# Two-layer graph attention: TensorE's score products issued for two items ahead of every second slot

## The diff under test

At the head of an even slot TensorE makes the scores of items n and n + 1, one after the other; at the head of an odd slot it makes none. `scores` itself, its waits, the buffers and the programs of the other engines stay as they are.

```diff
             def frame(fr):
                 for n in range(fr.slots):
-                    if fr.cur:
+                    if fr.cur and n % 2 == 0:
                         scores(fr, n)
+                        scores(fr, n + 1)
                     for piece in range(PIECES):
                         item, off = before(n, SLOT_SUM + piece)
                         if item % CHUNK == 0 and fr.has(off) and (fr.cur or off == -1) and item < ITEMS:
```

## The computation

```python
q = (x @ Wq.T).reshape(B, N, 12, 32)          # k the same; v with a bias
a = jnp.einsum('bnhd,bmhd->bhnm', q, k) * 384 ** -0.5 + bias[:, None]
a = jax.nn.softmax(a, axis=-1)                # bias = 2 * adj in layer 0, adj in layer 1
o = jnp.einsum('bhnm,bmhd->bnhd', a, v).reshape(B, N, 384)
x = _layernorm(x + o @ Wo.T + bo)
```

## The kernel as it stood

| what | value |
| --- | --- |
| time, median of 3 runs | 4136.19 us |
| span of the profiled execution | 4134.1 us |
| TensorE matmul (PE) busy | 4064.5 us, 98% |
| TensorE weight load (PEld) busy | 2701.2 us, 65% |
| VectorE (DVE) busy | 3279.0 us, 79% |
| ScalarE (ACT) busy | 2962.9 us, 72% |
| GpSimd (POOL) busy | 857.9 us, 21% |
| chain that ended last | PE 97%, ACT 1%, issue 1%, DVE 1% |
| mean granted TensorE clock | 0.995 of full speed |

### One profiled run, no edit

How to read it: one execution, slowest core, us unless ns; L and a number is a source line. 1 busy time by engine, 2 the same in 40 slices (tenths; PEclk the granted TensorE clock), 3 DMA queues, 4 the chain that set the end, 5 groups by cost and what they waited for, 6 DMA issues and landing times.

```text
span 4134.1 us, 91629 instructions
## 1 busy us (share of the span) xinstructions
PE 4064.5 (98%) x31104; PEld 2701.2 (65%) x31104; DVE 3279.0 (79%) x5636; ACT 2962.9 (72%) x5313; POOL 857.9 (21%) x1873
## 2 busy tenths in 40 slices
PE   6999999999999999999999999999999999999998
PEld 3666666666666666666666666666666666666665
DVE  3787878878788787887878888787887888878786
ACT  3776867767677676867768677686776867768675
POOL 1122122221122212222211222121222122211222
PEclk8999999999999999999999999999999999999999
DMA  4332333424234242333423333243332334323331
GB/s 127 85 111 74 105 93 105 120 68 110 81 103 120 69 113 81 102 112 83 119 68 102 105 91 111 74 113 95 94 109 72 107 95 108 110 74 99 94 78 37
DMA packets 268419, 394.55 MB, mean 95 GB/s; under 512 B 61200, under 2 KB 147344, under 8 KB 267920
## 3 DMA queue, kind: packets, MB, share of 16 engines
q1 hardware_dynamic: 259216, 362.07, 32.7%
q0 software_dynamic: 8704, 26.22, 1.8%
HBM read 161.56 MB, written 25.17 MB: 45 GB/s over the span
## 4 chain that ended last, share of the span: by engine, by line
PE 97%; ACT 1%; issue 1%; DVE 1%; SPq 0%; DMA 0%; POOL 0%; DVEq 0%; ACTq 0%; POOLq 0%
PE ps_turn L531 34%; PE ps_out L552 19%; PE ps_scores L519 17%; PE ps_shared L462 12%; PE ps_shared L494 6%; PE ps_shared L482 6%; PE ps_out L503 2%; PE ps_shared L472 1%; SPq L326 0%; ACT probs L631 0%; DMA x_in<-in_x 0%; DVE probs_turned L710 0%; ACT x_turned L614 0%; DMA w_even<-in_weights 0%; ACT probs_turned L640 0%
## 5 line engine op out<-in xcount | busy, mean ns | idle before, releaser
L687 DVE CUSTOM_DVE_ANT_0 probs<-ps_scores,adj_sb,factors 128x1024 f32<-128x1024 f32 x1536 | 1966.7, 1280 | 145.8 <-PE ps_scores L519 116.3
L631 ACT ACTIVATE probs<-probs,neg_max 128x1024 f32<-128x1024 f32 x1536 | 1760.0, 1146 | 116.8 <-DVE neg_max L687 113.4
L531 PEld LDWEIGHTS ps_turn<-ident,probs 128*128 128x128 f32 x12288 | 1385.6, 141 | 537.9 <-issue 378.1
L531 PE MATMUL ps_turn<-ident,probs 128*128 128x128 f32 x12288 | 1628.7, 275 | 9.1 <-ACT probs_turned L640 3.8
L640 ACT ACTIVATE probs_turned<-ps_turn 128x512 f32<-128x512 f32 x1536 | 917.7, 597 | 856.3 <-PE ps_turn L531 840.7
L710 DVE COPY probs_turned<-ps_turn 128x512 f32<-128x512 f32 x1536 | 1055.1, 687 | 463.4 <-PE ps_turn L531 448.5
L519 PE MATMUL ps_scores<-k_stack,q_stack 128*128 128x512 f32 x3072 | 1201.4, 472 | 18.9 <-issue 10.6
L552 PE MATMUL ps_out<-probs_turned,values 128*32 128x256 f32 x12288 | 821.6, 385 | 0.8 <-ACT probs_turned L640 0.8
L519 PEld LDWEIGHTS ps_scores<-k_stack,q_stack 128*128 128x128 f32 x3072 | 498.9, 191 | 166.7 <-issue 81.0
L552 PEld LDWEIGHTS ps_out<-probs_turned,values 128*32 128x32 f32 x12288 | 321.2, 109 | 412.2 <-issue 247.0
L333 POOL TENSOR_TENSOR part_lo<-part_lo,part_hi 128x512 f32<-128x512 f32 x188 | 241.8, 1286 | 1446.4 <-ACT part_hi L610 1274.5
(11 more groups left out here) (39 smaller groups left out, 1603.3 us busy)
## 6 DMA issues: line engine op xcount, KB each, us to landing
adj_sb<-in_adj SPq DMA_DIRECT2D x64, 1024.0 KB, 5.2
k_stack<-part_hi SPq DMA_DIRECT2D x768, 64.0 KB, 2.0
k_stack<-part_lo SPq DMA_DIRECT2D x768, 64.0 KB, 2.0
q_stack<-part_hi SPq DMA_DIRECT2D x760, 64.0 KB, 2.0
q_stack<-part_lo SPq DMA_DIRECT2D x760, 64.0 KB, 2.0
out<-res POOLq DMA_DIRECT2D x126, 192.0 KB, 2.5
x_in<-out SPq DMA_DIRECT2D x66, 192.0 KB, 3.4
x_in<-in_x SPq DMA_DIRECT2D x64, 192.0 KB, 3.3
```

What stands on the lines that cost most here:

```text
L531: last = nc.tensor.transpose(ps_turn[:, half, P * k:P * (k + 1)], probs[:, n % RING, HALF * half + P * k:HALF * half + P * (k + 1)], ident[:])
L631: nc.scalar.activation(probs[:, n % RING, :], probs[:, n % RING, :], ACT.Exp, bias=neg_max[:, c % 2, col:col + 1], scale=-1.0, accum_out=r ...
L687: nc.vector.tensor_tensor_reduce(out=probs[:, n % RING, :], in0=ps_scores[:, n % 2, :], in1=adj_sb[:, qt, :], scale=consts[:, fr.odd, 0:1] ...
```

## Forecast, written ahead of the run

The prediction took TensorE, busy for 98% of the span, to bound the kernel. It summed 4136 + 85 for waits in the loop - 30 for back-to-back scores to about 4190 us, range 4115 to 4265 us.

## Measured

Slower: a run takes 2.4% more time than it did.

The changed kernel takes 4233.74 us (median of four runs, 4232.05 to 4235.28) against 4135.92 us for the kernel before (median of its three runs above and one more, 4131.06 us): 97.8 us more, a ratio of 1.024 with a 95% interval of 1.0226 to 1.0255. Over the 16 frames that is 6.1 us each.

The account below looks back on a forecast made before the run.

Parts of the forecast that it names:

- a loop of waits over two slots: From scores of item n + 1 through VectorE's move and shift to scores of n + 3: about 85 us lost.
- the loop just fits in the plainest slots: In slots without VectorE statistics between move and shift, the loop takes 4.9 us against TensorE's own 4.98 us.
- the waits come from VectorE alone: TensorE waits only for VectorE's late shift, 0.3 to 0.8 us in about ten pairs a frame; no ScalarE wait counted.
- back-to-back scores save about 30 us: Two score products in a row on TensorE save 0.1 us in 20 pairs of a frame, about 30 us.
- it might end near 4085 us: Strongest opposing case: doubled scores give back about 80 us against 30 us of waits; chance of faster 0.2.

Follow-up runs that it names:

- the best variant: Changed kernel, VectorE's even-slot residual (except slot 16), statistics and norm behind the next shift, pairing undone in pairs 14, 24, 32, 62, 72, 88: 4156.7 us.

## Review

### Why the prediction was right in direction and off in size

The forecast was 4190 us and the kernel took 4233.74: 54 us of loss were forecast and 97.8 measured.

**The main cause, stated outright.** With two score products ahead of every second slot, TensorE waits for other engines. The scores of an odd item need VectorE's shift of the odd item before, to free their buffer. On VectorE that shift now stands behind the move of a transposed half, and the transposes for that move stand behind the second score product. Where VectorE also has layer-norm work between move and shift, TensorE's scores wait 0.2 to 0.9 us. With this work put behind the shift (all but one residual) and everything else as changed, the kernel took 4184.16 us instead of 4233.74: 49.6 of the 97.8 us come from there. Other waits in the same loop add some 10 us or more, and waits for ScalarE, told below, about 27.

**That the pairing closes a loop of waits over two slots and loses about 85 us to it: right in mechanism, near in size.** The starts of the slots show 60 to 70 us in this loop (10 us are in slots 32 and 33, which wait for ScalarE as well), most of it in seven pairs of slots by 0.19 to 0.85 us each. The forecast was about ten pairs by 0.3 to 0.8; its 5 us a frame are 80 us over 16 frames and not 85, which makes little difference. Undoing the pairing in 14 pairs with a late shift gave 4174.81 us, 58.9 us back.

**That the loop just fits in the plainest slots (4.9 us against TensorE's 4.98): right.** Such a pair takes 4.98 us before and after. In the trace after, the shift ends 0.40 us before the scores that need it start.

**That the waits come from VectorE alone: wrong by omission.** Single scores between two groups of transposes had hidden ScalarE's emptying of a PSUM half, 0.60 us plus the signals. Without them the second transposes waited. Undoing only the three pairs where this is so gave 4214.23 us, 19.5 us back. Two more pairs, where the next product for the shared PSUM buffer stood right behind ScalarE's drain of a projection, lose 0.45 us a frame, 7 us in all; undoing them with the rest returned them to the times of before. This is about 27 us that the sum did not have: it put waits for ScalarE at nothing, without a reason.

**That back-to-back scores save about 30 us: wrong, and of all steps the one that missed by most.** Two products in a row do save 0.17 us ahead of a weighted sum (1.11 against 1.28). But the order also makes transposes be followed by a weighted sum, and that takes 1.02 us against the 0.85 us before scores. The net saving in the plainest pair is 0.00 us, and 27 of the 48 pairs of a frame changed by at most 0.1 us each and gained 0.05 us together, under 1 us over the whole kernel. Had it been priced at nothing, the same sum would have read 4136 + 85 = 4221 us; the measured 4233.74 is that plus ScalarE's waits of 27 us, less an overestimate of the loop by 15 us or more. That the two errors in the loop and in ScalarE's waits offset one another in part is luck.

**That it might end near 4085 us, if the doubled scores saved 0.15 us in most pairs: fell,** for the same reason. Nor does each double issue cost TensorE time: with VectorE's work moved and 42 of 48 pairs still double, the kernel took 4156.7 us.

**That order and not load is at work on VectorE: shown.** Its busy time was 3279.0 us before and 3250.2 us after, and 3245.5 us in the kernel that won 49.6 us back by VectorE's order alone. On the kernel before, that order (with the one residual moved too) won nothing: 4158.01 us, 23 us slower. The Trainium skill, page "TensorE: Matmul & The Clock Gate", section "Architectural detail: the array is 16× 32×32, not 1× 128×128", says that VectorE's and ScalarE's queues are strictly first in, first out. The trace agrees: the shift of the item in slot 29 started at 1957.47 us, after the statistics, though both score products issued at 1951.74 had ended by 1953.13.

**What stays open.** 21 us over the kernel before remain in the best variant; about 9 of them are in slots 32 and 33. There the scores waited for the shift and the transposes for ScalarE; with the work on VectorE moved, the transposes waited for VectorE's late move instead. Single scores with VectorE's order as it was brought these two slots to 4.76 us, against 5.22 in the best variant and 4.63 before; the two were not joined in one run. The gain from the single issue in 14 pairs was 58.9 us and not the 70 us that these pairs lose. About 10 us of that are two pairs, single between double ones, that became 0.45 and 0.16 us longer: the trace shows TensorE waiting there for ScalarE, 0.57 and 0.15 us a frame. A third score buffer, which would open the loop, wasn't tried.

### What to carry to other kernels

Moving work earlier on an engine that is always busy pays if it shortens a wait or a step; here there was no wait to shorten (4.1 us), what one step won the next one lost, and the score product that left the odd slot had hidden waits for ScalarE. Before grouping steps by two, write down the loop through each two-deep buffer with everything that stands between its steps in the program order of the other engines, slot by slot, and compare it with the bottleneck's own time for those slots: a loop estimated at 4.9 us against 4.98, with 0.40 us of slack in the trace, leaves no room for 0.73 us of statistics (0.55 and 0.18). Price a change of order by all its new neighbours, not only by the pair that it brings together.

### What the runs showed of the hardware

- The step of a group of matmuls on TensorE depends on what follows it. Eight 128x128 transposes took 0.85 us before scores and 1.02 us before the weighted sum; one score product took 0.64 us before the weighted sum, and two in a row took 1.11 together. A swap of neighbours saved 0.17 us and cost 0.17 us.
- A score product between two groups of transposes took no time at all: the second group started 1.46 us after the first with it and without it, both times 0.14 us after ScalarE's move of 0.60 us had ended.
- Moving a residual of 0.56 us behind a shift of 1.28 us on VectorE cost 1.0 to 1.3 us a frame in a single pair of slots, because a projection on TensorE waited for the shared buffer: the control on the kernel before was 23 us slower for it.
